# A quantised gated layer: row maxima turned by VectorE and ordered by DMAs instead of by TensorE

## Chip, core and metric

The kernel runs on one core of one Trainium2 chip. The metric is the device time of one execution in microseconds (us), lower is better. Three runs of the kernel before took 1527.66, 1527.86 and 1530.12 us; the median is 1527.86 us.

## What is computed

`x` is 64 x 128 tokens of 512 features, all float32.

```python
scale = cond @ norm_w.T + 1.0
h = x * (scale[:, None, :] * rsqrt(mean(x * x) + EPS))
u = h @ up_w.T                                  # up_w: 4096 x 512
val, gate = split(u, 2)                         # 2048 each
h = val * gelu(gate, approximate=False)
s = 127.0 / clip(max(abs(h), axis=-1), 1e-05)   # one per token
hq = clip(round(h * s), -128, 127) / s
y = hq @ ternary(down_w).T                      # down_w: 512 x 2048
return y + x
```

The part that the change touches is `max(abs(h), axis=-1)`: one maximum over 2048 hidden features for every token.

## The kernel before

**Tiling.** The 8192 tokens are taken in 16 groups of 512 (`TG = 4` tiles of 128). In a group the hidden activations are held with features on the 128 partitions and tokens along the row, so that a token's maximum lies across partitions. A group has 8 units (`NU`), each for 2 x 128 value and gate features. A unit is seven products of 12 matmuls each (float16 high and low parts, after Winograd's form of Strassen's scheme), issued by `unit` in the order V1, V2, T2, T3, T1, T4, G2; they signal `p1_ready`, `p2_ready`, `p6_ready`, `p7_ready`, `p5_ready`, `p4_ready` and `p3_ready`. Between the products ScalarE copies the first (`copy_p1`), the third (`copy_u2`) and the fourth (`copy_p7`) out of PSUM; VectorE adds (`value1`, `gate2`, `value2`), ScalarE takes the two Gelus, and VectorE multiplies (`glu2`, `glu1`). ScalarE then takes magnitudes (`magnitude`) and VectorE folds them into `runmax2` (`max_step`).

**Down stage.** TensorE runs its program in a written order: eight units of group g, then `down(g - 1)`, the quantised product of the group before (four tiles i = 0 to 3 of 16 matmuls, 512 wide). Behind tile 1 of it `turn_max(g)` turns four 128 x 128 float32 blocks of `runmax2` into PSUM (`stat_ps`), VectorE reduces them to one maximum per token and makes the factor `stok` (`token_scales`), and behind tile 2 `spread_scales(g)` spreads the factors over the partitions by four more turns. VectorE multiplies and rounds (`quant_scale`, `quant_round`) unit by unit during the next group. `add_residual` drains each tile of `down`.

**Order on VectorE.** `group(g)` holds its work beside the eight units and `between(g)` its work beside the down stage. In unit 0 there stand `quant_round(g-1, 0)`, `value1`, `gate2`, `quant_scale(g-1, 1)`, `value2`, `glu2`; `glu1` of a unit stands at the head of the next one.

**Order on ScalarE.** Unit 1 holds `copy_p1`, `magnitude` of unit 0 (which waits for `glu1` of unit 0), the two squares of `square_pair` for the rows of the group after, and then `copy_u2`, for which TensorE waits before its fifth product (`pe.wait_ge(u2_copied, n + 1)`). The last group has no `square_pair`.

**The first two groups.** While group 0 is computed the weights are prepared, and there is no down stage between group 0 and group 1. In group 1 (`special=True`) `turn_max(0)` stands in unit 0 behind the third product and `spread_scales(0)` behind the fifth, and VectorE takes `token_scales(0)` behind `value1` and `quant_scale(0, 0)`, `quant_round(0, 0)` behind `gate2`, with the small `weight_mean` before `glu2`.

**DMA.** All transfers of the kernel before are issued by SyncE, in a written order.

Of the kernel before, what the change touches and what calls it, by code (L numbers as in the profile page):

```python
# [5 lines left out]
F32 = mybir.dt.float32  # L6
# [7 lines left out]
P = 128  # L14
# [26 lines left out]
def bass_bitlinear_glu_kernel(  # L41
# [28 lines left out]
    scale_dram = nc.dram_tensor("scale_scratch", [NBATCH, D], F32).ap()  # L70

    with ExitStack() as ctx:
# [38 lines left out]
        sundo = sb("sundo", [P, 1], F32)  # L111
        mtok = sb("mtok", [P, TG], F32)
# [121 lines left out]
        maxT_ready = sem("maxT_ready")  # L234
        mraw_ready = sem("mraw_ready")
# [336 lines left out]
        def _(act):  # L572
# [72 lines left out]
            def magnitude(g, u):  # L645
                n = g * NU + u
                act.wait_ge(h1_ready, n + 1)
                act.wait_ge(h2_ready, n + 1)
                src = h_pair(u).rearrange("p (j s n) -> p s j n", j=2, s=2)
                if u == 0:  # L650
                    if not isinstance(g, int) or g > 0:
                        act.wait_ge(maxT_ready, g)
                    act.activation(runmax2[:, :, :, :], src, ACT.Abs).then_inc(abs_ready, 1)  # L653
                else:
                    dst = tcd[:, :, :].rearrange("p s (j n) -> p s j n", j=2)
                    act.activation(dst, src, ACT.Abs).then_inc(abs_ready, 1)  # L656
# [10 lines left out]
            def gelu1(g, u):  # L667
                n = g * NU + u
                act.wait_ge(p3_ready, n + 1)
                if not isinstance(n, int) or n > 0:  # L670
                    act.wait_ge(h1_ready, n)
                max_taken(g, u)
                act.activation(td, f_ps[u % 2], ACT.Gelu, scale=unscale[:, u, 1:2]).then_inc(gelu1_ready, 1)  # L673

# [116 lines left out]
            magnitude(0, NU - 1)  # L791

            def group(g, more, rounding=False):
# [25 lines left out]
                if more:  # L819
                    high_sums(g + 1, 1)  # L820

# [17 lines left out]
        def _(dve):  # L839
# [76 lines left out]

            def quant_scale(g, u):
                dve.wait_ge(sbc_ready, g + 1)
                dve.tensor_tensor(two(h_pair(u)), two(h_pair(u)),  # L919
                                  stat_ps.unsqueeze(1).to_broadcast([P, 2, NT]), ALU.mult).then_inc(hscaled, 1)  # L920
# [8 lines left out]
            def token_scales(g):  # L929
                dve.wait_ge(maxT_ready, g + 1)  # L930
                dve.tensor_reduce(mtok[:, :], stat_ps.rearrange("p (i f) -> p i f", i=TG), AX_X,
                                  ALU.max).then_inc(mraw_ready, 1)
# [151 lines left out]
            fold_max(0)  # L1084

# [36 lines left out]
            def between(g, more=True):  # L1122
                add_residual(g - 1, 0, down_ps[0])
                add_residual(g - 1, 1, down_ps[1])
                token_scales(g)
                add_residual(g - 1, 2, down_ps[0])
                quant_scale(g, 0)
                if not more:
                    quant_round(g, 0, q_last)
                    quant_scale(g, 1)  # L1130
# [3 lines left out]
            def group(g, more):  # L1134

                for u in range(NU):
# [3 lines left out]
                    quant_round(g - 1, u, q)  # L1140
                    if u > 0:
                        max_step(g, u - 1)
                    value1(n, u)
                    if more:
                        tile_of_unit(g, u)
                    gate2(n, u)
                    if u < NU - 1:
                        quant_scale(g - 1, u + 1)
# [15 lines left out]
            between(G - 1, False)  # L1164
# [8 lines left out]
        def _(pe):  # L1173
# [55 lines left out]
            def unit(g, u, par, preparing=False, special=False):  # L1229
# [34 lines left out]
                if special and u == 0:  # L1264
                    turn_max(0)
# [20 lines left out]
                if special and u == 0:  # L1286
                    spread_scales(0)
# [18 lines left out]
            def turn_max(g):  # L1306
                pe.wait_ge(max_ready, g + 1)
# [11 lines left out]
            def down(g):  # L1319
# [3 lines left out]
                for i in range(TG):  # L1323
# [7 lines left out]
                    if i == 1:  # L1331
                        turn_max(g + 1)
                    if i == 2:
                        spread_scales(g + 1)
# [99 lines left out]
```

## Time and profile before

| | us |
|---|---|
| median of three runs | 1527.86 |
| profiled execution | 1527.22 |
| its span | 1525.4 |
| TensorE matmuls busy | 1461.1 (96%) |
| VectorE busy | 1003.3 (66%) |
| ScalarE busy | 706.0 (46%) |
| GpSimd busy | 332.1 (22%) |
| four turns of `runmax2`, 16 times: matmuls busy | 9.7 |

Lines of the profile name an engine (PE is TensorE, DVE VectorE, ACT ScalarE, POOL GpSimd, SPq SyncE's queue), a line of the kernel, the operation and what it writes and reads. A matmul's modelled end overlaps the start of the next one, so distances on TensorE are read from start to start. Matmuls and turns are recorded on the lines of their helpers: L1201 is `product`, L1328 `down`, L1175 `turn`.

### The profile page before, as it was taken

The page shows a single profiled execution, that of the slowest core. Times are in us where ns is not written, and L with a number is a line of the kernel's source. Part 1 is how long each engine was busy: PE and PEld are TensorE (multiplying, and loading weights), DVE is VectorE, ACT ScalarE, POOL GpSimd, SP SyncE. Part 2 cuts the span into 40 slices and gives each one's busy share as a digit, 9 for nine tenths or more (in the row PEclk, how much of TensorE's full clock was granted, in tenths as well). Part 3 has the DMA queues.
Part 4 walks back from the last instruction along what each step waited for, and adds up shares of the span by engine and source line. Part 5 has one row for each costly group of instructions (what it writes and reads, how often), then busy time and mean ns, then how long its engine had stood idle before and what let it go on. Part 6 is the DMA issues. An engine that isn't in the chain of part 4 may idle for free.

```text
span 1525.4 us, 30598 instructions
## 1 busy us (share of the span) xinstructions
PE 1461.1 (96%) x12133; PEld 1205.1 (79%) x12164; DVE 1003.3 (66%) x1348; ACT 706.0 (46%) x1149; POOL 332.1 (22%) x390
## 2 busy tenths in 40 slices
PE   5797799999999999999999999999999999999997
PEld 3686687887878788887878788787878878787883
DVE  5587477676757667665766766575776757576566
ACT  5576464553534355353435434353544535354342
POOL 4476012121121212012121201212221122222000
PEclk9899899999999999999999999999999999999999
DMA  4274896656666565766555475665557566555623
GB/s 145 103 223 167 306 242 181 205 168 194 187 186 178 163 208 149 208 192 181 183 163 191 149 225 184 173 189 164 183 156 221 183 189 197 144 180 156 197 105 83
DMA packets 175972, 274.57 MB, mean 180 GB/s; under 512 B 125296, under 2 KB 125872, under 8 KB 158448
## 3 DMA queue, kind: packets, MB, share of 16 engines
q1 hardware_dynamic: 175856, 272.83, 59.3%
q8 instruction: 96, 1.57, 0.4%
q14 instruction: 20, 0.16, 0.0%
HBM read 215.78 MB, written 27.39 MB: 159 GB/s over the span
## 4 chain that ended last, share of the span: by engine, by line
issue 70%; POOL 15%; PE 10%; DMA 2%; DVE 1%; ACT 1%; SPq 1%; POOLq 0%; DVEq 0%; ACTq 0%
PE banks L1201 7%; POOL xs L534 3%; PE banks L1328 2%; POOL ssum L526 2%; POOL ssum L528 2%; POOL ssum L518 1%; POOL rstd L485 1%; POOL xs L524 1%; POOL ssum L519 1%; POOL tmpw L509 1%; DMA wwin<-ws_scratch 1%; POOL stage L492 1%; POOL xs L521 1%; POOL tmpw L499 1%; PE banks L1392 0%
## 5 line engine op out<-in xcount | busy, mean ns | idle before, releaser
L1201 PE MATMUL banks<-hT,wwin 128*128 128x256 f16 x7680 | 871.7, 274 | 36.0 <-ACT ta L630 20.2
L1201 PEld LDWEIGHTS banks<-hT,wwin 128*128 128x128 f16 x7680 | 752.7, 98 | 130.7 <-issue 21.0
L1201 PE MATMUL banks<-hT,wres 128*128 128x256 f16 x3072 | 361.9, 275 | 3.9 <-DVE wres L859 3.9
L1201 PEld LDWEIGHTS banks<-hT,wres 128*128 128x128 f16 x3072 | 302.7, 99 | 44.0 <-DVE hT L1021 4.3
L880 DVE TENSOR_TENSOR tcd<-banks,tcd 128x512 f32<-128x512 f32 x128 | 88.5, 691 | 224.1 <-PE banks L1201 224.1
L910 DVE TENSOR_TENSOR runmax<-tcd,runmax 128x1024 f32<-128x1024 f32 x112 | 141.1, 1260 | 112.6 <-ACT tcd L656 112.6
L1328 PE MATMUL banks<-tern,q 128*128 128x512 bf16 x930 | 210.5, 379 | 1.6
L630 ACT COPY ta<-banks 128x512 f32<-128x512 f32 x128 | 74.9, 585 | 218.1 <-PE banks L1201 218.1
L1328 PEld LDWEIGHTS banks<-tern,q 128*128 128x128 bf16 x960 | 93.9, 98 | 103.4
L919 DVE TENSOR_TENSOR h<-h,banks 128x1024 f32<-128x1024 f32 x128 | 154.8, 1211 | 0.0
L665 ACT ACTIVATE tcd<-tcd,unscale 128x512 f32<-128x512 f32 x128 | 92.4, 722 | 133.9 <-DVE tcd L880 132.3
L673 ACT ACTIVATE tcd<-banks,unscale 128x512 f32<-128x512 f32 x128 | 88.0, 687 | 138.9 <-PE banks L1201 138.5
L656 ACT ACTIVATE tcd<-h 128x1024 f32<-128x1024 f32 x112 | 118.6, 1059 | 29.9 <-DVE h L900 29.9
L636 ACT COPY tb<-banks 128x512 f32<-128x512 f32 x128 | 74.4, 581 | 112.6 <-PE banks L1201 112.6
L661 ACT COPY tcd<-banks 128x512 f32<-128x512 f32 x128 | 74.9, 585 | 100.7 <-PE banks L1201 91.8
L479 POOL TENSOR_TENSOR msq<-ssq,rms_consts 128x2 f32<-128x2 f32 x32 | 6.2, 195 | 519.2 <-ACT ssum L578 519.2
L894 DVE SCALAR_TENSOR_TENSOR h<-tb,unscale,tcd 128x512 f32<-128x512 f32 x128 | 103.2, 806 | 17.1 <-ACT tcd L665 0.7
L900 DVE SCALAR_TENSOR_TENSOR h<-ta,unscale,tcd 128x512 f32<-128x512 f32 x128 | 104.3, 815 | 4.3 <-ACT tcd L673 0.6
L875 DVE TENSOR_TENSOR ta<-banks,ta 128x512 f32<-128x512 f32 x128 | 87.7, 685 | 25.3 <-ACT runmax L653 13.7
L534 POOL TENSOR_TENSOR xs<-ssum,xs 128x512 f16<-128x512 f32 x60 | 70.1, 1189 | 153.6 <-ACT xs L599 153.6
L952 DVE SCALAR_TENSOR_TENSOR xres<-banks,ctok,xres 128x512 f32<-128x512 f32 x64 | 47.7, 749 | 78.8 <-PE banks L1328 74.9
L885 DVE TENSOR_TENSOR tb<-banks,tb 128x512 f32<-128x512 f32 x128 | 87.7, 685 | 10.4 <-PE banks L1201 10.4
(111 smaller groups left out, 859.5 us busy)
## 6 DMA issues: line engine op xcount, KB each, us to landing
wwin<-ws_scratch SPq DMA_DIRECT2D x120, 1280.0 KB, 5.7
xres<-in_x_dram SPq DMA_DIRECT2D x68, 256.0 KB, 7.1
out_dram<-xres SPq DMA_DIRECT2D x128, 128.0 KB, 2.4
xin<-in_x_dram SPq DMA_DIRECT2D x60, 256.0 KB, 4.1
ws_scratch<-wwin SPq DMA_DIRECT2D x8, 1280.0 KB, 7.4
stage<-in_L_cond_up_w_dram SPq DMA_DIRECT2D x16, 512.0 KB, 5.3
sc<-scale_scratch SPq DMA_DIRECT2D x60, 128.0 KB, 3.7
q<-in_L_cond_down_w_dram SPq DMA_DIRECT2D x5, 1024.0 KB, 8.2
```

What stands on the lines that cost most here:

```text
L534: pool.tensor_tensor(xs[:, 2 * i:2 * i + 2, 1, :], ssum[:, 2 * i:2 * i + 2, :], xs[:, 2 * i:2 * i + 2, 0, :], ALU.subtract).then_inc(lo_re ...
L656: act.activation(dst, src, ACT.Abs).then_inc(abs_ready, 1)
L665: act.activation(tc, tc, ACT.Gelu, scale=unscale[:, u, 1:2]).then_inc(gelu2_ready, 1)
L673: act.activation(td, f_ps[u % 2], ACT.Gelu, scale=unscale[:, u, 1:2]).then_inc(gelu1_ready, 1)
L875: dve.tensor_tensor(t, v_ps, t, ALU.add).then_inc(val1_ready, 1)
L880: dve.tensor_tensor(tc, f_ps[u % 2], tc, ALU.add).then_inc(gate2_ready, 1)
L894: dve.scalar_tensor_tensor(out=h_half(u, 1), in0=two(tb[:, :]), scalar=unscale[:, u, 0:1], in1=two(tc), op0=ALU.mult, op1=ALU.mult).then_i ...
L900: dve.scalar_tensor_tensor(out=h_half(u, 0), in0=two(ta[:, u % 2, :]), scalar=unscale[:, u, 0:1], in1=two(td), op0=ALU.mult, op1=ALU.mult) ...
L910: dve.tensor_tensor(rm, tcd[:, :, :], rm, ALU.max).then_inc(maxstep, 1)
L919: dve.tensor_tensor(two(h_pair(u)), two(h_pair(u)), stat_ps.unsqueeze(1).to_broadcast([P, 2, NT]), ALU.mult).then_inc(hscaled, 1)
L1201: last = pe.matmul(ps[:, jj * TH:(jj + 1) * TH], wtile(u, w, w_part, jj, k), hT[:, par, a, a_part, k, :], start=fresh and first, stop=jj = ...
L1328: last = pe.matmul(down_ps[i % 2], q[:, k * NT + i * P:k * NT + (i + 1) * P], tern[:, k * D:(k + 1) * D], start=k == 0, stop=k == NF - 1)
```

## The change

Except for the last group, the maxima no longer pass through TensorE. VectorE turns each half of `runmax2` in 32 x 32 blocks behind the first residual sum (two transposes of 128 x 256 float32) and reduces the blocks (two reductions) into `mpart`, 128 x 4 x 4. ScalarE stores `mpart` to DRAM by four DMAs in pieces of 16 bytes, waits until they have landed, and loads the four parts of every token into `mquad` by one DMA. `token_scales` waits for that load; it and the spreading of the factors move from the down stage into unit 0 of the next group, where group 1 had them before: `spread_scales(g - 1)` behind the fifth product, `quant_scale(g - 1, 0)` and `quant_round(g - 1, 0)` behind `gate2`. For group 0 `turn_blocks(0)` follows `fold_max(0)`, and `order_max(0)` stands on ScalarE behind `magnitude(0, 7)` and ahead of `copy_p1` of group 1. The last group keeps the way through TensorE (`between_last`).

```diff
@@ line 68 @@
     downw_t = down_w.rearrange("(t p) f -> t p f", p=P)
     ws_dram = nc.dram_tensor("ws_scratch", [NU, P, STREAM * BLK], F16).ap()
     scale_dram = nc.dram_tensor("scale_scratch", [NBATCH, D], F32).ap()
+    max_dram = nc.dram_tensor("max_scratch", [4, 4, 32, TG], F32).ap()
 
     with ExitStack() as ctx:
         def sb(name, shape, dt):
@@ line 109 @@
         spow = sb("spow", [P, 1], F32)
         sinv = sb("sinv", [P, 1], F32)
         sundo = sb("sundo", [P, 1], F32)
+        mpart = sb("mpart", [P, 4, TG], F32)
+        mquad = sb("mquad", [P, 4, TG], F32)
         mtok = sb("mtok", [P, TG], F32)
         minv = sb("minv", [P, TG], F32)
         stok = sb("stok", [P, TG], F32)
@@ line 232 @@
         maxstep = sem("maxstep")
         max_ready = sem("max_ready")
         maxT_ready = sem("maxT_ready")
         mraw_ready = sem("mraw_ready")
         mtok_ready = sem("mtok_ready")
         minv_ready = sem("minv_ready")
@@ line 649 @@
                 src = h_pair(u).rearrange("p (j s n) -> p s j n", j=2, s=2)
                 if u == 0:
                     if not isinstance(g, int) or g > 0:
-                        act.wait_ge(maxT_ready, g)
+                        act.wait_ge(mpart_ready, 2 * g)
                     act.activation(runmax2[:, :, :, :], src, ACT.Abs).then_inc(abs_ready, 1)
                 else:
                     dst = tcd[:, :, :].rearrange("p s (j n) -> p s j n", j=2)
@@ line 671 @@
                     act.wait_ge(h1_ready, n)
                 max_taken(g, u)
                 act.activation(td, f_ps[u % 2], ACT.Gelu, scale=unscale[:, u, 1:2]).then_inc(gelu1_ready, 1)
+
+            def order_max(g):
+
+                act.wait_ge(mpart_ready, 2 * g + 2)
+                for c in range(4):
+                    act.dma_start(max_dram[c].rearrange("b t i -> t b i"),
+                                  mpart[c * 32:(c + 1) * 32, :, :]).then_inc(mpart_stored, 16)
+                act.wait_ge(mpart_stored, 64 * (g + 1))
+                act.dma_start(mquad[:, :, :], max_dram.rearrange("c b t i -> (b t) c i")).then_inc(mquad_loaded, 16)
 
             def sum_magnitudes(t):
                 act.wait_ge(rawsum_loaded[t % 2], 16 * (t // 2 + 1))
@@ line 789 @@
                 if c == 7:
                     sum_magnitudes(3)
             magnitude(0, NU - 1)
+            order_max(0)
 
             def group(g, more, rounding=False):
 
@@ line 818 @@
                 magnitude(g, NU - 1)
                 if more:
                     high_sums(g + 1, 1)
+                    order_max(g)
 
             group(1, True, True)
             with act.Fori(0, 6) as r:
@@ line 914 @@
                 dve.tensor_tensor(runmax2[:, :, 0, :], runmax2[:, :, 0, :], runmax2[:, :, 1, :],
                                   ALU.max).then_inc(max_ready, 1)
 
+            def turn_blocks(g):
+
+                for s in range(2):
+                    dve.wait_ge(max_ready, g + 1)
+                    dve.transpose(runmax2[:, s, 1, :], runmax2[:, s, 0, :]).then_inc(blocks_turned, 1)
+                dve.wait_ge(blocks_turned, 2 * g + 2)
+                for s in range(2):
+                    dve.tensor_reduce(mpart[:, :, 2 * s:2 * s + 2].rearrange("p b i -> p i b"),
+                                      runmax2[:, s, 1, :].rearrange("p (i b n) -> p i b n", i=2, b=4), AX_X,
+                                      ALU.max).then_inc(mpart_ready, 1)
+
             def quant_scale(g, u):
                 dve.wait_ge(sbc_ready, g + 1)
                 dve.tensor_tensor(two(h_pair(u)), two(h_pair(u)),
@@ line 926 @@
                 dve.tensor_scalar(dst[:, 2 * u * NT:(2 * u + 2) * NT], h_pair(u), ROUND, ROUND, ALU.add,
                                   ALU.subtract).then_inc(q_ready, 1)
 
-            def token_scales(g):
-                dve.wait_ge(maxT_ready, g + 1)
-                dve.tensor_reduce(mtok[:, :], stat_ps.rearrange("p (i f) -> p i f", i=TG), AX_X,
-                                  ALU.max).then_inc(mraw_ready, 1)
+            def token_scales(g, last=False):
+                if last:
+                    dve.wait_ge(maxT_ready, 1)
+                    dve.tensor_reduce(mtok[:, :], stat_ps.rearrange("p (i f) -> p i f", i=TG), AX_X,
+                                      ALU.max).then_inc(mraw_ready, 1)
+                else:
+                    dve.wait_ge(mquad_loaded, 16 * g + 16)
+                    dve.tensor_reduce(mtok[:, :], mquad[:, :, :].rearrange("p c i -> p i c"), AX_X,
+                                      ALU.max).then_inc(mraw_ready, 1)
                 dve.wait_ge(mraw_ready, g + 1)
                 dve.tensor_scalar(mtok[:, :], mtok[:, :], CLIP, None, ALU.max).then_inc(mtok_ready, 1)
                 dve.wait_ge(mtok_ready, g + 1)
@@ line 1082 @@
             glu1(NU - 1, NU - 1)
             max_step(0, NU - 1)
             fold_max(0)
+            turn_blocks(0)
 
             def tile_of_unit(g, u):
 
@@ line 1119 @@
             fold_max(1)
             output_scales(0)
 
-            def between(g, more=True):
+            def between(g):
+                add_residual(g - 1, 0, down_ps[0])
+                turn_blocks(g)
+                add_residual(g - 1, 1, down_ps[1])
+                add_residual(g - 1, 2, down_ps[0])
+                add_residual(g - 1, 3, down_ps[1])
+
+            def between_last(g):
                 add_residual(g - 1, 0, down_ps[0])
                 add_residual(g - 1, 1, down_ps[1])
-                token_scales(g)
+                token_scales(g, True)
                 add_residual(g - 1, 2, down_ps[0])
                 quant_scale(g, 0)
-                if not more:
-                    quant_round(g, 0, q_last)
-                    quant_scale(g, 1)
+                quant_round(g, 0, q_last)
+                quant_scale(g, 1)
                 add_residual(g - 1, 3, down_ps[1])
                 output_scales(g)
 
@@ line 1137 @@
                     n = g * NU + u
                     if u > 0:
                         glu1(n - 1, u - 1)
-                    quant_round(g - 1, u, q)
-                    if u > 0:
+                        quant_round(g - 1, u, q)
                         max_step(g, u - 1)
+                    else:
+                        token_scales(g - 1)
                     value1(n, u)
+                    if u == 0:
+                        output_scales(g - 1)
                     if more:
                         tile_of_unit(g, u)
                     gate2(n, u)
+                    if u == 0:
+                        quant_scale(g - 1, 0)
+                        quant_round(g - 1, 0, q)
                     if u < NU - 1:
                         quant_scale(g - 1, u + 1)
                     value2(n, u)
@@ line 1161 @@
             group(G - 2, True)
             between(G - 2)
             group(G - 1, False)
-            between(G - 1, False)
+            between_last(G - 1)
             for u in range(2, NU):
                 quant_scale(G - 1, u)
                 if u % 2 == 0:
@@ line 1261 @@
                     pe.wait_ge(ws_loaded[u % 2], 16 * (4 * g - 4 + u // 2 + 1))
                 pe.wait_ge(p1_copied, n + 1)
                 product(ps, u, T2, S2, par, False).then_inc(p6_ready, 1)
-                if special and u == 0:
-                    turn_max(0)
                 turn_behind(2)
 
                 if n > 0:
@@ line 1283 @@
                     ready_block(u, T1)
                 pe.wait_ge(u2_copied, n + 1)
                 product(ps, u, T1, S1, par, False).then_inc(p5_ready, 1)
-                if special and u == 0:
-                    spread_scales(0)
+                if g > 0 and u == 0:
+                    spread_scales(g - 1)
                 turn_behind(4)
 
                 if u == 0:
@@ line 1303 @@
                 product(ps, u, G2, S4, par, False).then_inc(p3_ready, 1)
                 turn_behind(6)
 
-            def turn_max(g):
-                pe.wait_ge(max_ready, g + 1)
+            def turn_max():
+                pe.wait_ge(max_ready, G)
                 for i in range(TG):
                     last = turn(stat_ps[:, i * P:(i + 1) * P], runmax2[:, i // 2, 0, (i % 2) * P:(i % 2 + 1) * P],
                                 ident[:, :])
@@ line 1328 @@
                         last = pe.matmul(down_ps[i % 2], q[:, k * NT + i * P:k * NT + (i + 1) * P],
                                          tern[:, k * D:(k + 1) * D], start=k == 0, stop=k == NF - 1)
                     last.then_inc(down_ready, 1)
-                    if i == 1:
-                        turn_max(g + 1)
-                    if i == 2:
-                        spread_scales(g + 1)
+                    if g == G - 2 and i == 1:
+                        turn_max()
+                    if g == G - 2 and i == 2:
+                        spread_scales(G - 1)
 
             pe.wait_ge(consts_ready, 1)
             pe.wait_ge(nw_loaded, 32)
```

## Rows read from the trace of the kernel before

**Rows 1.** The page, part 1: busy time, share, instructions.

```profile
PE 1461.1 (96%) x12133; PEld 1205.1 (79%) x12164; DVE 1003.3 (66%) x1348; ACT 706.0 (46%) x1149; POOL 332.1 (22%) x390
```

**Rows 2.** Stretches: busy time of each engine, granted clock, DMA share, GB/s.

```profile
603.24:691.98 88.74, 88.11 (x742) 72.88 (x744) 58.42 (x78) 39.53 (x65) 17.32 (x23) 1.00 0.63 181
176.00:182.00 6.00, 6.00 (x58) 5.45 (x56) 4.42 (x8) 1.73 (x3) 0.00 (x0) 1.00 1.01 428
```

**Rows 3.** Waits of TensorE from 256 to 1490: total, times, longest (us).

```profile
PE banks L1201 <- DMA wwin<-ws_scratch: 4.5, 5, 1.7
```

**Rows 4.** Timeline of one down stage: start, duration (us), engine, line, idle before.

```profile
603.24 6.85 PE L1328 MATMUL banks<-tern,q 128*128 128x512 bf16 x31
...
607.56 0.69 DVE L914 TENSOR_TENSOR runmax<-runmax 128x512 f32<-128x512 f32 x1
...
608.17 0.75 DVE L952 SCALAR_TENSOR_TENSOR xres<-banks,ctok,xres 128x512 f32<-128x512 f32 x1
...
609.93 0.60 PE L1175 MATMUL banks<-ident,runmax 128*128 128x128 f32 x4
...
610.37 3.62 PE L1328 MATMUL banks<-tern,q 128*128 128x512 bf16 x15
...
613.82 0.60 PE L1175 MATMUL banks<-ident,stok 128*128 128x128 f32 x4
...
617.71 2.78 PE L1201 MATMUL banks<-hT,wres 128*128 128x256 f16 x24
...
619.30 0.58 ACT L630 COPY ta<-banks 128x512 f32<-128x512 f32 x1 [10.55 <-PE banks L1201]
...
626.88 1.36 PE L1201 MATMUL banks<-hT,wres 128*128 128x256 f16 x11
```

**Rows 5.** Timeline of group 1, units 0 and 1.

```profile
171.93 1.23 DVE L910 TENSOR_TENSOR runmax<-tcd,runmax 128x1024 f32<-128x1024 f32 x1 [10.93 <-ACT tcd L656]
...
172.51 2.72 PE L1201 MATMUL banks<-hT,wwin 128*128 128x256 f16 x12 [10.44 <-ACT ta L630]
173.19 0.69 DVE L914 TENSOR_TENSOR runmax<-runmax 128x512 f32<-128x512 f32 x1
...
178.32 0.60 PE L1175 MATMUL banks<-ident,stok 128*128 128x128 f32 x4
178.52 0.69 DVE L880 TENSOR_TENSOR tcd<-banks,tcd 128x512 f32<-128x512 f32 x1 [1.45 <-PE banks L1201]
...
179.13 1.21 DVE L919 TENSOR_TENSOR h<-h,banks 128x1024 f32<-128x1024 f32 x1
...
182.12 0.68 DVE L885 TENSOR_TENSOR tb<-banks,tb 128x512 f32<-128x512 f32 x1
...
183.03 0.74 DVE L894 SCALAR_TENSOR_TENSOR h<-tb,unscale,tcd 128x512 f32<-128x512 f32 x1
...
184.47 1.06 ACT L653 ACTIVATE runmax<-h 128x1024 f32<-128x1024 f32 x1 [1.00 <-DVE h L900]
...
186.86 0.56 ACT L636 COPY tb<-banks 128x512 f32<-128x512 f32 x1
...
187.48 4.10 PE L1201 MATMUL banks<-hT,wwin 128*128 128x256 f16 x36 [0.70 <-ACT tb L636]
```

**Rows 6.** Timeline of unit 0 of the group of rows 4.

```profile
626.20 0.68 DVE L885 TENSOR_TENSOR tb<-banks,tb 128x512 f32<-128x512 f32 x1
...
627.02 0.75 DVE L894 SCALAR_TENSOR_TENSOR h<-tb,unscale,tcd 128x512 f32<-128x512 f32 x1
```

**Rows 7.** Groups by line: busy us, mean ns.

```profile
L934 DVE TENSOR_SCALAR mtok<-mtok 128x4 f32<-128x4 f32 x16 | 2.7, 170 | 0.6
```

**Rows 8.** Stores of line 363: issue (ns), landing (us), each min/median/max.

```profile
L363 SPq DMA_DIRECT2D out_dram<-xres x128: 466/597/1487, 262.9 to 1522.7; - x128
...
DMA to landing us min/median/max: 2.2/2.4/3.7
```

**Rows 9.** Loads of line 315: landing (us), min/median/max.

```profile
DMA to landing us min/median/max: 3.5/4.8/8.8
```

More of the change, by code:

```diff
@@ L234, in bass_bitlinear_glu_kernel @@
         maxT_ready = sem("maxT_ready")
+        blocks_turned = sem("blocks_turned")
+        mpart_ready = sem("mpart_ready")
+        mpart_stored = sem("mpart_stored")
+        mquad_loaded = sem("mquad_loaded")
         mraw_ready = sem("mraw_ready")
```

## The prediction, on record before the changed kernel was run

> **What bounds the kernel now.** I read the page first. TensorE's matmuls are busy for 96% of the span and VectorE and ScalarE for 66% and 46% [rows 1]. One steady group (rows 2, first line) lasts 88.74 us with 88.11 of them busy at a granted clock of 1.00. The waits of TensorE over the steady part come next: all that the view lists is 4.5 us in five waits for weight loads [rows 3]. So in groups 2 to 15 TensorE is the path: what it no longer does comes off the time, and what holds it is added. The timelines of a down stage and of group 1 [rows 4, 5] give the prices. Group 1 matters most, since its first unit already runs in the order that the change gives to every group.
>
> **The turns that go.** In a down stage the turns of `runmax2` start at 609.93 and the next product at 610.37 [rows 4]: 0.44 us on TensorE. Fifteen of the sixteen sets go (the last group keeps its own): 15 x 0.44 = 6.6 us off. The turns of `stok` only move, from the down stage into unit 0 of the next group, and cost their 0.44 us in either place.
>
> **VectorE's new work in the down stage.** Two transposes and two reductions of 256 elements. The trace has neither kind at that length, so I bound them. A 128 x 1024 operation takes 1.23 us and a 128 x 512 one 0.69 [rows 5], which is 0.54 us per 512 elements over a fixed 0.15; 256 elements give 0.42 (an estimate). Lower end 0.17, the 128 x 4 operation of rows 7; upper end 0.69, as for 512. I take 0.42, with starts 0.34 apart. In steady groups `fold_max` starts at 607.56 and the first residual sum at 608.17 for 0.75 us [rows 4], so the four new operations end near 610.5 (609.5 to 611.6). The second residual sum becomes ready at 609.93, where tile 1 ends, and is needed before tile 3, 3.45 us after the turns' old place, near 613.4: no cost.
>
> **The way through DRAM, steady groups.** ScalarE is idle for 10.55 us before its copy at 619.30 [rows 4], and this covers the DMAs. No row shows a DMA of ScalarE; nearest are SyncE's stores (issue 0.466 / 0.597 / 1.487 us, landing 2.2 / 2.4 / 3.7) [rows 8] and its loads from DRAM (3.5 / 4.8 / 8.8) [rows 9]. Four issues at 0.6 from 610.5: the last starts at 612.3, has landed at 614.7; the load is issued by 615.3 and lands at 619.5. The maxima of 16 elements, clip, reciprocal and factor are four operations of about 0.2 us each with their semaphores [rows 7], so `stok` is there near 620.4. What is needed when: with 0.88 us of turns out of the down stage, unit 0 starts at 617.71 - 0.88 = 616.83. A unit of seven products lasts 626.88 - 617.71 = 9.17, so 1.31 each. ScalarE's first copy can start at 619.30 - 0.88 = 618.42 and may be 0.4 later; the factors are needed at the end of the fifth product, 616.83 + 6.55 = 623.38. Slack 3 us on both. By the slowest store rows (issue 1.487, landing 3.7) ScalarE would be free at 610.5 + 4.46 + 3.7 + 1.49 = 620.2, 1.4 too late. I take zero.
>
> A plain copy that turns data by its access pattern is 19 times slower than the transposing DMA, says the Trainium skill (VectorE: DVE Perf Modes, section "The three transpose paths"), where the destination's innermost stride is large. Here the pieces stay whole, 16 bytes each, and only their order changes; no run here shows such a copy yet. If the rule held, it would be the late route among the rivals.
>
> **The same way in front of group 1.** Here no down stage covers it. TensorE's third product of group 1 starts at 172.51, after 10.44 us of waiting for ScalarE's copy of the first one [rows 5]. The change puts `order_max(0)` ahead of that copy. `fold_max` starts at 173.19 and takes 0.69; one operation that reads the one ahead waits 0.14 (182.12 + 0.68 to the start of the next in the plain order, 626.20 + 0.68 to 627.02 [rows 6]). So: transposes from 174.02 to 174.78, reductions to 175.65, four issues with the last starting at 177.5, landed at 179.9, the load's issue 0.6, the copy of 0.56 and 0.06 to TensorE: 181.1. The third product starts 181.1 - 172.51 = 8.6 us later. Low end with issue 0.466 and landing 2.2: 7.9 us. High end with 1.487 and 3.7: 13.4 us. The sixteen DMA engines are busy for all of the stretch from 176 to 182 (share 1.01 at 428 GB/s [rows 2]), which leans to the high side; I take 8.6. The factors: load issued at 179.9, landed 184.7, `stok` at 185.6, against the fifth product's end at 181.1 + (178.32 - 172.51) - 0.5 = 186.4: hidden by 0.8.
>
> HBM's part of a DMA's latency is 0.2 us on average and 2 us at high load, says the Trainium skill (DMA: Bandwidth & Descriptors, section "Latency and other measured facts"). If the full stretch above counts as high load, the wait for the stores would be an estimated 1.8 us longer and the sum 1.8 to 3.6 us higher.
>
> **The moved tail of unit 0, and unit 1.** Before, `quant_scale(g, 0)` ran in the down stage and `quant_round(g, 0)` at the head of unit 0. Now both stand between `gate2` and `quant_scale(g, 1)`, so `value2`, `glu2` and `glu1` come later, and with them ScalarE's `magnitude` of unit 0, the two squares behind it, and `copy_u2` of unit 1, for which TensorE waits. Group 1 shows what this gives [rows 5]. The fifth product of unit 0 ends at 178.32 (the turns start), `gate2` 178.52, first `quant_scale` 179.13, `value2` 182.12, `glu2` 183.03, the magnitude 184.47, `copy_u2` 186.86, and the fifth product of unit 1 starts at 187.48, behind a wait for that copy: 9.16 us from end to start. Without a wait it is 0.44 for the turns and six products at 1.31, 8.30. Group 1 has the small `weight_mean` between `value2` and `glu2`: 0.91 between their starts, against 0.82 in a plain unit [rows 6]. That leaves 9.07 against 8.30, a loss of 0.77 us per group. It comes in groups 2 to 14, thirteen times; group 1 has it already, and the last group has no squares (1.6 us), which ends it. 13 x 0.77 = 10.0 us. Bounds: 0.5 if the chain packs tighter, 0.86 as group 1 reads: 6.5 to 11.2 us. Behind this wait VectorE sits idle until the fifth product of unit 1 ends, so it doesn't pile up.
>
> **Sum**, against the profiled execution's 1527.22: - 6.6 + 10.0 + 8.6 = +12.0, 1539.2 us. The median of the runs lies 0.6 above that execution, so 1539.8.
>
> **The rivals.**
> 1. *The way through DRAM is late in every group.* For it: eight 2 KB-row DMAs and three other kinds are issued in the same stretch, and pieces of 16 bytes have no row. Against: the stores in just that stretch land in 2.4 us. Price: with the load landing after 8.8 instead of 4.8 us, `stok` is at 624.4, 1.0 late, in 14 groups: 1539.8 + 14 = 1554.
> 2. *Not slower: ScalarE's chain in unit 1 holds nothing.* One mechanism, in unit 1, priced at 10.0 us; it decides when the chain from the fifth product of unit 0 is under 8.3 us instead of 9.07, for instance because group 1's own loads and weight work stretched it there. Time 1539.8 - 10.0 = 1529.8, 0.13% above before. Against: every operation in that chain has its plain length in rows 5.
> 3. *Only the turns count:* as rival 2, and ScalarE's hold ahead of group 1 costs nothing. 1527.9 - 6.6 = 1521.3. It needs four issues, a landing and one more issue to fit where TensorE is already waiting.
>
> **Chances.** Forecast 0.67, late route 0.2, rival 2 0.1, rival 3 0.03. The forecast's own range adds its bounds: low 1527.9 - 6.6 + 6.5 + 7.9 = 1535.7, high 1527.9 - 6.6 + 11.2 + 13.4 = 1545.9. The range goes up to 1555 to hold most of rival 1, and a little down, to 1534; rivals 2 and 3 are left out. No change is what lies within 0.2% (3 us), about what a measurement of this kernel can tell. Faster 0.03, same 0.08 (rival 2, and some of its neighbours), slower 0.89.
>
> **What would show it.** Right: four turns fewer in each down stage; in unit 1 of groups 2 to 14 a new wait of TensorE for `copy_u2` of 0.6 to 0.8 us; the third product of group 1 near 181 behind a wait for `copy_p1` of about 19 us; no wait of TensorE at the turns of `stok`. Wrong: no waits for `copy_u2` outside group 1 (rival 2), or waits at the turns of `stok` or for `copy_p1` of unit 0 in each group (rival 1).

## The result and the profile after

The changed kernel takes 1553.58 us (median of four runs, 1547.35 to 1554.91) beside 1528.2 us for the kernel before: a ratio of 1.0156, 95% interval 1.0127 to 1.0184. The profiled execution took 1553.72 us, 26.5 us more than that of before. The forecast was slower by 12 us, so the sign came out as said and the size did not. The time lies inside the stated range, but by luck: the forecast's own sum ended at 1545.9, and the range reached 1555 only to hold a rival (late in every group) that came true in one group of fourteen.

The page of the changed kernel, first the busy times, then the DMA queues (packets, MB, share of the sixteen engines):

```profile
PE 1459.9 (94%) x12104; PEld 1193.4 (77%) x12104; DVE 1015.0 (65%) x1408; ACT 707.4 (46%) x1149; POOL 332.2 (21%) x390
...
q1 hardware_dynamic: 175856, 272.83, 57.9%
q10 hardware_dynamic: 16560, 0.25, 0.6%
```

TensorE is busy for 1.2 us less, in a span that is 26.4 us longer: the time went into waits. (The 6.6 us of turns do not show in full in the busy time, in part because each new wait leaves 0.16 us of the modelled end of a matmul uncovered, which counts as busy.) The second dynamic queue is ScalarE's. It carries 0.25 MB in 16,560 packets and takes 0.6% of the DMA engines, so their own load isn't what the kernel pays for.

The waits of TensorE from 256 us to the end (total, times, longest), which answer to [rows 3]:

```profile
PE banks L1248 <- ACT tb L643: 8.0, 13, 0.7
PE banks L1248 <- DMA wwin<-ws_scratch: 7.2, 10, 1.2
PE banks L1248 <- ACT ta L637: 1.2, 1, 1.2
```

The thirteen waits for `tb` (`copy_u2`) are new. The waits for weight loads were five with 4.5 us and are ten with 7.2. Only one wait is for `ta`, ScalarE's first copy of a unit.

The timeline in front of group 1 answers to the first rows of [rows 5]:

```profile
176.20 0.69 DVE L932 TENSOR_TENSOR runmax<-runmax 128x512 f32<-128x512 f32 x1
176.93 0.77 DVE L939 STREAM_TRANSPOSE runmax<-runmax 128x256 f32<-128x256 f32 x2
177.73 0.75 DVE L942 TENSOR_REDUCE mpart<-runmax 128x8 f32<-128x256 f32 x2
178.51 1.81 ACTq L686 DMA_DIRECT2D max_scratch<-mpart  x4
188.28 0.39 ACTq L689 DMA_DIRECT2D mquad<-max_scratch  x1
188.76 0.59 ACT L637 COPY ta<-banks 128x512 f32<-128x512 f32 x1 [13.85 <-DMA max_scratch<-mpart]
...
189.49 4.15 PE L1248 MATMUL banks<-hT,wwin 128*128 128x256 f16 x24 [26.92 <-ACT ta L637]
```

`fold_max` starts at 176.20. VectorE's four operations end by 178.5. ScalarE issues its four stores in 1.81 us, and then nothing happens on it until 188.28, when they have landed and it can issue the load. The third product starts at 189.49, 13.29 us after `fold_max` started. The forecast had 7.9 for that distance. What SyncE had issued just ahead of those stores:

```profile
173.99 0.33 SPq L425 DMA_DIRECT2D stage<-in_L_cond_down_w_dram  x1
174.37 0.42 SPq L359 DMA_DIRECT2D wwin<-ws_scratch  x1
174.85 0.42 SPq L425 DMA_DIRECT2D stage<-in_L_cond_down_w_dram  x1
175.31 0.69 SPq L425 DMA_DIRECT2D q<-in_L_cond_down_w_dram  x1
```

These are three loads of 1 MB and one of 1.25 MB.

A steady group (the one whose down stage starts at 714.75):

```profile
722.14 2.45 ACTq L686 DMA_DIRECT2D max_scratch<-mpart  x4
...
728.71 0.39 ACTq L689 DMA_DIRECT2D mquad<-max_scratch  x1
...
730.16 0.59 ACT L637 COPY ta<-banks 128x512 f32<-128x512 f32 x1 [10.01 <-PE banks L1248]
...
732.26 0.18 DVE L965 TENSOR_REDUCE mtok<-mquad 128x4 f32<-128x16 f32 x1 [2.74 <-DMA mquad<-max_scratch]
...
735.12 0.60 PE L1222 MATMUL banks<-ident,stok 128*128 128x128 f32 x4
...
743.58 0.57 ACT L643 COPY tb<-banks 128x512 f32<-128x512 f32 x1
...
744.20 1.05 PE L1248 MATMUL banks<-hT,wwin 128*128 128x256 f16 x8 [0.62 <-ACT tb L643]
```

The same way is hidden here. The stores go out at 722.14 and have landed before 728.71; ScalarE's next copy, at 730.16, is not held; from the end of the load's issue, 729.10, 1.1 us of the forecast's 3 us of slack are left. The load's wait ends at 732.26 on VectorE, and the turns of `stok` start at 735.12 without waiting. Then the moved tail shows: from 735.12, the end of the fifth product of unit 0, to the fifth product of unit 1 at 744.20 it is 9.08 us, where 8.30 would do.

### The profile page after: what moved, and what is told of

Read it like the earlier page. It is cut to its first block, busy times and chain, and to the rows that moved or that the text cites. A ratio compares the mean times of both kernels' runs of the same rounds, so it can differ in the third digit from the quotient of the medians.

```text
span 1551.8 us, 30704 instructions
## 1 busy us (share of the span) xinstructions
PE 1459.9 (94%) x12104; PEld 1193.4 (77%) x12104; DVE 1015.0 (65%) x1408; ACT 707.4 (46%) x1149; POOL 332.2 (21%) x390
## 3 DMA queue, kind: packets, MB, share of 16 engines
q10 hardware_dynamic: 16560, 0.25, 0.6%
## 4 chain that ended last, share of the span: by engine, by line
issue 66%; PE 15%; POOL 14%; DVE 1%; DMA 1%; ACT 1%; POOLq 0%; SPq 0%; DVEq 0%; ACTq 0%
PE banks L1248 11%; POOL xs L541 3%; PE banks L1373 3%; POOL ssum L533 2%; POOL ssum L535 1%; POOL ssum L525 1%; POOL rstd L492 1%; POOL xs L531 1%; POOL ssum L526 1%; PE banks L1222 1%; POOL tmpw L516 1%; POOL stage L499 1%; DMA wwin<-ws_scratch 1%; POOL tmpw L506 0%; PE banks L1437 0%
```

## What the time consists of

Distances on TensorE are start to start. A wait as the profile lists it starts at the modelled end of a matmul and comes out 0.16 us shorter than the shift of the starts (0.62 against 0.78 at 744.20), so 0.16 is added per listed wait.

| term | forecast, us | in the two profiles, us |
|---|---|---|
| third product of group 1 held | +8.6 | +14.0 (13.29 + 0.68, since before it started 0.68 ahead of `fold_max`) |
| `fold_max(0)` itself later, 173.19 to 176.20 | 0 | +3.0 |
| fifteen sets of turns | -6.6 | -6.6 |
| wait for `copy_u2`, thirteen times | +10.0 (0.77 each) | +10.1 (0.78 each) |
| waits for weight loads | 0 | +3.5 (7.2 + 1.6, less 4.5 + 0.8) |
| ScalarE's first copy late, once, in group 2 | 0 | +1.4 |
| sum | +12.0 | +25.4 of 26.4 in the span |

The starts of the down stages bear this out. Group 1's starts at 250.91 before and at 267.45 after, 16.5 us later, which is 14.0 + 3.0 less one set of turns. From there to the down stage of group 15 it is 1238.1 us before and 1247.8 after, 9.6 more, where the other terms add up to 8.8; the rest of the open 1.0 us stands behind it.

## The experiments

Each experiment is compared with runs of the kernel before on its own chip. The medians of that kernel were 1530.13 us (group 0 through TensorE, quiet stores, moved tail, squares late), 1530.76 us (hold added, squares of the kernel before, both repairs, DMAs added) and 1528.9 us (the three kernels with the earlier load). In each expectation "theory A" is the account that I held to be right.

### Group 0 through TensorE

```diff
             magnitude(0, NU - 1)
-            order_max(0)
...
-            turn_blocks(0)
...
                 product(ps, u, T2, S2, par, False).then_inc(p6_ready, 1)
+                if special and u == 0:
+                    turn_max(0)
```

(with the semaphore counts of the other groups lowered by one)

> The changed kernel, but the maxima of group 0 go through TensorE as before (turns behind the third product of group 1); groups 1 to 14 keep the way through DRAM. Theory A (more than half of the loss is ScalarE's hold ahead of group 1, where the four stores took 8.4 us to land): the third product of group 1 starts near 172 to 175 instead of 189.5, the time is 1553.6 - 14 = 1539.6 us, or 1536.6 if the 3 us by which that stretch already began later belong to the change too. Theory B (the loss lies in the steady groups: moved tail, late weight loads): the time falls by the forecast's 8.6 us at most, 1545 us.

Measured: 1538.79 us (1536.17 to 1540.12), ratio 1.0051, interval 1.0034 to 1.0068. The third product of group 1:

```profile
172.26 2.72 PE L1249 MATMUL banks<-hT,wwin 128*128 128x256 f16 x12 [11.11 <-ACT ta L637]
```

It is back where it was before [rows 5], 14.8 us of the whole time with it. The remaining loss of some 8.7 us lies in the steady groups: the waits for `copy_u2` stay (13 with 8.2 us), and so do those for weights (9 with 8.1 us). Theory A holds: the hold ahead of group 1 with the later start of that stretch is the larger part of the loss.

### The stores with nothing queued ahead of them

```diff
             sp.wait_ge(asum_ready, KD)
             sp.wait_ge(wT_ready, 7 * NU)
+            sp.wait_ge(mpart_stored, 64)
             load_raw(0)
```

> The changed kernel, but SyncE waits until ScalarE's four stores of group 0 have landed before it issues the next loads (down-weights and unit 1's weights, 4.3 MB together). Theory A (the stores of 16 bytes stand behind those loads in the DMA engines): the stores land 2.5 to 3.5 us after their issue instead of 8.4, the third product of group 1 starts 5 us earlier relative to fold_max, 1548.5 us, less whatever the later loads cost in group 1 (up to 4 us back, seen as ScalarE or TensorE waiting for those loads). Rival (first DMA of ScalarE's queue, or 16-byte pieces, cost 8 us whatever is in flight): landing stays at 8 us and the time at 1553 us or above.

Measured: 1544.46 us (1541.09 to 1551.79), ratio 1.0077, interval 1.0056 to 1.0099. The profiled execution was the slowest of these, 1551.79 us; its timeline:

```profile
175.56 0.69 DVE L933 TENSOR_TENSOR runmax<-runmax 128x512 f32<-128x512 f32 x1
...
177.88 1.79 ACTq L687 DMA_DIRECT2D max_scratch<-mpart  x4
181.75 0.42 ACTq L690 DMA_DIRECT2D mquad<-max_scratch  x1
...
183.00 5.14 PE L1249 MATMUL banks<-hT,wwin 128*128 128x256 f16 x24 [19.50 <-ACT ta L638]
...
187.27 0.18 DVE L966 TENSOR_REDUCE mtok<-mquad 128x4 f32<-128x16 f32 x1 [3.56 <-DMA mquad<-max_scratch]
```

Same stores, same queue, same pieces of 16 bytes, first use of ScalarE's queue in both: issued from 177.88, landed before 181.75. From `fold_max` to the third product it is 7.44 us instead of 13.29, and 7.9 was forecast. So the 5.9 us between come of the four loads of SyncE shown above, all issued in the 4.5 us before the stores. The rival (first use, or the small pieces as such) is out. The loads now run beside `mquad`'s load, which is waited for until 187.27.

Most of it is given back within group 1: the third product starts 6.5 us sooner than in the changed kernel (183.00 and 189.49), the down stage of group 1 only 1.8 us (265.61 and 267.45). Weights are late once (a wait of 2.4 us), one wait for `copy_u2` is 0.7 us longer, and the two products behind the hold take 4.97 us at a granted clock of 0.51, nearly all at the lower level (1.2 GHz), where in the changed kernel they took 3.99 us at 0.64, the second of them mostly at 2.4 GHz. In both TensorE had stood idle through the hold. The median fell by 9 us, more than this profile shows; single executions of the kernels with this hold lie 8 to 15 us apart, and I rest the size of the landing on the timeline. What quiet stores are worth in the whole time is not shown more closely than that.

### The hold added to the kernel before

```diff
             magnitude(0, NU - 1)
+            order_max(0)        # stores zeros, loads them back, nothing reads them
```

> The kernel before with the same five DMAs once, on ScalarE between magnitude(0, 7) and copy_p1 of group 1, storing zeros that nothing reads; ScalarE waits until the stores have landed. No transposes and nothing moved. Theory A (loaded queue): the stores are issued at 172 to 174, land 8 us after the last issue behind SyncE's 4.3 MB, and the third product of group 1 starts near 183 instead of 172.5: +10 us. If the stretch ahead of it is also 3 us later (fold_max at 176 instead of 173), the presence of these DMAs in the program shifts it by a way not yet known; if not, the 3 us are of the single executions.

Measured: 1543.25 us (1537.57 to 1548.32), ratio 1.0092, interval 1.0065 to 1.0119.

```profile
170.43 2.02 ACTq L689 DMA_DIRECT2D max_scratch<-mpart  x3
...
172.48 0.65 ACTq L689 DMA_DIRECT2D max_scratch<-mpart  x1
...
174.58 0.69 DVE L934 TENSOR_TENSOR runmax<-runmax 128x512 f32<-128x512 f32 x1
178.79 0.40 ACTq L692 DMA_DIRECT2D mquad<-max_scratch  x1
...
180.01 2.72 PE L1221 MATMUL banks<-hT,wwin 128*128 128x256 f16 x12 [17.12 <-ACT ta L638]
```

Here the stores need not wait for VectorE and go out from 170.43, ahead of most of SyncE's loads. The last, issued at 172.48, is seen as landed at 178.79, and the third product starts at 180.01: 3 us sooner than the 183 that I expected. Three of the four stores were ahead of SyncE's four loads, issued from 172.37 on. The last had one load ahead of it and three issued in the 1.2 us behind it, and still took 6.3 us to land. One store is thin ground, but it says that what is issued right behind a store can delay it too.

The kernel loses 12.5 us with nothing but five DMAs of 2 and 8 KB, because ScalarE waits in place. In its profile the third product is 7.5 us later than in the kernel before (of which `fold_max` itself is 1.4), and a wait for weights of 3.5 us follows in group 1, where the kernel before has none.

### The moved tail alone

```diff
+                    else:
+                        token_scales(g - 1)
...
+                    if u == 0:
+                        quant_scale(g - 1, 0)
+                        quant_round(g - 1, 0, q)
```

(on the kernel before: turns of `runmax2` in the down stage as ever, no DMAs of ScalarE, `spread_scales(g - 1)` in unit 0)

> The kernel before with the moved tail alone: maxima turned by TensorE in the down stage as before, but token_scales, the spreading of the factors and quant_scale/quant_round of unit 0 stand in unit 0 of the next group. No transposes of VectorE, no DMAs of ScalarE. Theory A (the chain to copy_u2 in unit 1 costs 0.78 us in groups 2 to 14, whatever way the maxima take): +10.1 us, 1538.3 us, thirteen waits for copy_u2 of 0.62 us as the profile counts them. Rival (the wait comes of the DMAs or of VectorE's new work): 1528 us and no such waits. Waits for weight loads in unit 6: about 5 as before if they are of the run and not of the tail, about 10 if the moved tail brings them.

Measured: 1540.62 us (1536.13 to 1542.03), ratio 1.0062, interval 1.0044 to 1.0081, 10.5 us above the kernel before by the medians and 9.5 by the ratio, where 10.1 were expected. Its waits of TensorE from 256 us on:

```profile
PE banks L1209 <- ACT tb L636: 7.7, 13, 0.7
PE banks L1209 <- DMA wwin<-ws_scratch: 4.3, 6, 1.5
```

Thirteen waits for `copy_u2` with no DMA of ScalarE and no transpose in the kernel: the chain is the cause, as theory A says.

### The squares out of that chain

```diff
-                        if u in (1, 6):
+                        if u == 6 or (rounding and u == 1):
                             square_pair(g + 1, u // 6)
...
                     copy_p7(g, u)
                     if more:
+                        if u == 1 and not rounding:
+                            square_pair(g + 1, 0)
```

> The changed kernel with one thing moved on ScalarE: in unit 1 of groups 2 to 14 the two squares stand behind copy_p7 instead of ahead of copy_u2. Theory A (the wait of 0.78 us is the chain glu1, magnitude, squares, copy_u2): without 1.6 us of squares in it the chain ends 0.8 us before it is needed, the waits for copy_u2 outside group 1 vanish, 1553.6 - 10.1 = 1543.5 us. Rival (the squares only change places and hold gelu2, then the third last product, instead): no gain or under 3 us, with a new wait of TensorE for gate2 or gelu1 in unit 1 or 2.

Measured: 1543.73 us (1538.15 to 1552.87), ratio 1.0083, interval 1.0046 to 1.0121. Waits from 256 us on:

```profile
PE banks L1250 <- DMA wwin<-ws_scratch: 8.3, 6, 3.2
PE banks L1250 <- ACT ta L637: 1.1, 1, 1.1
```

No wait for `copy_u2` is left, and none for a Gelu's product has come in its place. The median is 9.9 us under the changed kernel's, where 10.1 were expected. The same edit on the kernel before is the control:

> The kernel before with the squares of unit 1 behind copy_p7 in groups 2 to 14. It has no wait for copy_u2 outside group 1. Theory A: no change, within 1 us of the kernel before. Rival (the squares' place itself gives or costs time, by the preparation of the next rows coming 1.6 us later): the waits for weight loads in unit 6 change, by 2 us or more either way.

Measured: 1530.92 us, ratio 1.0000, interval 0.9985 to 1.0014, and in its profile

```profile
PE banks L1203 <- DMA wwin<-ws_scratch: 2.8, 5, 1.1
```

so the place of the squares is worth nothing by itself; it repairs the moved tail only.

### Both repairs

> The changed kernel with both repairs: group 0's maxima through TensorE, and in groups 2 to 14 the squares of unit 1 behind copy_p7. Theory A (the hold ahead of group 1 and the chain to copy_u2 are the two large terms, the rest is small): 1538.8 (group 0 through TensorE alone) less 13 x 0.78 = 10.1, 1528.7 us, between 1 us under and 2 us over the kernel before run beside it, although 15 - 1 = 14 sets of turns (6.2 us) are gone: the gain is eaten by about 3.5 us of added waits for weight loads and 1.3 us of ScalarE coming late once in group 2. Rival (the extra weight-load waits were chance): 4 to 6 us faster than before.

Measured: 1525.52 us (1519.8 to 1529.88, 12 runs), ratio 0.9971, interval 0.9956 to 0.9986.

```profile
PE banks L1251 <- DMA wwin<-ws_scratch: 7.3, 9, 1.4
...
PE banks L1251 <- ACT ta L637: 0.6, 1, 0.6
```

This is faster than before by 5.2 us by the medians and 4.4 by the ratio, better than my 1528.7 and within the rival's 4 to 6. Yet the rival's reason does not hold: the waits for weights are still 7.3 us in nine places. Against group 0 through TensorE alone the squares are worth 13.3 us by the medians, 3 more than thirteen waits of 0.78 explain; the two were timed on different chips, and these 3 us stay open.

### Are those waits of ScalarE's DMAs?

```diff
                     high_sums(g + 1, 1)
+                    order_max(g)        # zeros; the maxima go through TensorE as before
```

> The kernel before with ScalarE's five DMAs per group added in groups 1 to 14 at the place where the change has them (behind high_sums), storing a tile of zeros and loading it back; nothing reads the result, and the maxima go through TensorE as before. Theory A (the DMAs in the down stages lengthen the other transfers, and this brings the 3 us of extra waits for weight loads in unit 6): +2.5 to +4 us, seven or more waits for weight loads from 256 us on with 7 us in all. Rival (chance or other causes): same as before within 1 us, about five such waits with 4.5 us.

Measured: 1531.05 us, ratio 0.9999, interval 0.9981 to 1.0017.

```profile
PE banks L1221 <- DMA wwin<-ws_scratch: 3.8, 7, 1.2
```

The 56 stores and 14 loads are free where ScalarE is idle, and as issued here they don't bring the waits for weights. But here they need not wait for VectorE and go out sooner than in the change. In the group whose down stage starts at 606.72:

```profile
611.32 0.32 ACTq L689 DMA_DIRECT2D max_scratch<-mpart  x1
...
614.13 1.97 SPq L349 DMA_TRANSPOSE hT<-xs  x1
```

The stores are 2.8 us ahead of SyncE's transposing DMA; in the changed kernel both are issued at once (722.14 and 722.15). They land in 1.9 us (median) instead of 3.6. So my theory is refuted only for DMAs issued at this earlier moment; that the same DMAs beside SyncE's transpose and row loads bring the waits is not tested.

Over all profiles without the whole way through DRAM (before, tail alone, squares, DMAs alone, hold alone) these waits come to 2.8 to 5.7 us, in the five with it to 7.2 to 8.3, one execution each. Neither the moved tail nor the DMAs alone bring them, and what in the combination does stays open.

### The weight load of unit 6 issued earlier

The waits all stand in unit 6, whose load SyncE issues behind two loads of rows and two of scales. The edit puts it ahead of them, in three kernels:

```diff
                             turn_sums(g + 1, 0, par)
+                            load_weights(n + 5, 5)
                             load_x(g + 1, 1)
```

(and not again at unit 5)

> The kernel before with one edit on SyncE in groups 2 to 14: the load of unit 6's weights is issued ahead of the two rows and two scales of the next group instead of behind them, 3.4 us earlier. Theory A (the waits for weight loads in unit 6 come of that late issue): they vanish, -4.5 to -5.3 us, 1525 to 1526 us. Rival (late rows hold the squares in unit 6 instead): no gain and a new wait for ScalarE in unit 6.

> Both repairs of the change (group 0 through TensorE, squares behind copy_p7) and unit 6's weight load issued ahead of the rows. Theory A: the 7.3 us of waits in nine places go with 0.16 us each not listed, 1525.5 - 8.7 = 1517 us. Against e9 this is 8 us less; by the fourteen sets of turns (6.2 us) less 13 x 0.09 and 0.6 for ScalarE late in group 2 it is 4.5 us less. Which of the two holds tells whether the extra waits for weights were all that kept e5_both from the gain of the turns.

> The changed kernel with the same edit on SyncE. Theory A: 7.2 us of waits in ten places go with 0.16 us each not listed, -8.8 us, 1544.8 us; the hold ahead of group 1 (14 us) and the thirteen waits for copy_u2 stay. Rival: the waits for copy_u2 or others take their place and the time stays near 1553.

Measured, on the kernel before: 1524.26 us, ratio 0.9973 (0.996 to 0.9987). On the change with both repairs: 1519.54 us (1518.83 to 1521.62), ratio 0.9947 (0.9931 to 0.9963), the fastest kernel of this case. On the changed kernel: 1547.7 us (1541.75 to 1550.55), ratio 1.0126 (1.0097 to 1.0154), 5.9 us under the changed kernel's median, not 8.8. The waits of TensorE from 256 us on, of the kernel before with the edit:

```profile
PE banks L1202 <- ACT tb L637: 1.2, 1, 1.2
```

of the repaired change with it:

```profile
PE banks L1252 <- ACT ta L638: 1.1, 2, 0.7
```

and of the changed kernel with it:

```profile
PE banks L1249 <- ACT tb L644: 10.9, 15, 1.4
PE banks L1249 <- ACT ta L638: 1.1, 1, 1.1
```

No wait for weights is left in any of them. In the third, two more waits for `copy_u2` have come (15 with 10.9 us instead of 13 with 8.0), so 3 us of the gain were given back. The repaired change lies 4.7 us under the kernel before when both have the edit. I had put 8 against 4.5. The medians rule out the 8, but their scatter does not tell 4.5 from the whole 6.2 of fourteen sets of turns. The two profiles do. Down stages of the repaired change with the edit:

```profile
867.22 13.98 PE L1379 MATMUL banks<-tern,q 128*128 128x512 bf16 x64
...
954.83 13.98 PE L1379 MATMUL banks<-tern,q 128*128 128x512 bf16 x64
```

A group without waits takes 87.61 us from down stage to down stage there, and 88.05 in the kernel before with the edit (870.36 to 958.41): 0.44 less, with no remains. From the first to the fifteenth down stage it is 1228.14 against 1234.35 us, 6.2 less.

## Why the prediction missed

**The hold ahead of group 1 was mis-sized, and this is the step that failed.** Every part of that chain was right within 0.6 us but one. I had four operations on VectorE ending 2.46 us after `fold_max` starts; they took 2.3 (0.42 us each estimated, 0.418 measured). Four issues took 1.8 us, not 2.4. The landing of the last store was taken as 2.4 us, SyncE's usual one [rows 8], with 3.7 as the upper end. It took 8.4, and the delay of the third product, 14.0 us, came out above even the high end of 13.4. The view of ScalarE's stores in the changed kernel (issue in ns, landing in us, min/median/max):

```profile
L686 ACTq DMA_DIRECT2D max_scratch<-mpart x60: 309/466/1328, 178.5 to 1436.2; - x60
...
DMA to landing us min/median/max: 1.4/3.6/8.4
```

There was a warning [rows 2]: the DMA engines were busy for all of 176 to 182. I wrote that this leans to the high side and then kept the mean. But the busy share alone does not tell: where the rows that I priced from were taken it is high too, 0.96 from 616 to 621 in the kernel before. What differs is how much was queued. A set of these stores in the kernel before:

```profile
262.89 5.36 SPq L363 DMA_DIRECT2D out_dram<-xres  x8
```

They follow two row loads and two scale loads, 0.75 MB together, and the load of 1.25 MB is issued behind the eighth, at 268.30. In front of group 1 it was 4.3 MB in 1.3 us. The quiet-stores run shows the whole distance at 7.4 us (forecast 7.9) once nothing is queued.

The Trainium skill says that DMAs of all engines run on the same sixteen DMA engines and interleave (DMA: Bandwidth & Descriptors, section "Issuing engines are not separate DMA queues"). The runs agree: another queue did not pass SyncE's, 8.4 us against some 2.5 for the same stores. The Trainium skill's figures for HBM's latency, 0.2 us on average and 2 us at high load (DMA: Bandwidth & Descriptors, section "Latency and other measured facts"), would have added an estimated 1.8 us to the wait for the stores; the trace has 6.0. The factor of 19 that the Trainium skill gives for plain copies that turn data by access pattern (VectorE: DVE Perf Modes, section "The three transpose paths") isn't seen here: with nothing queued these 16-byte pieces land in at most 2.5 us, where SyncE's plain stores take 2.4.

**The start of that stretch.** `fold_max` started 3.0 us later than before. In the profiles that have none of ScalarE's DMAs up to there it starts between 171.73 and 175.69; the latest is the kernel before with SyncE's edit, which differs from it only behind this stretch:

```profile
175.69 0.69 DVE L915 TENSOR_TENSOR runmax<-runmax 128x512 f32<-128x512 f32 x1
```

The five profiles with ScalarE's DMAs there have it at 174.58 to 176.20, 1.9 us later on average (175.5 and 173.6). In four of the five these DMAs come only behind `fold_max`. So the 3 us between the two profiles can be the scatter of single executions, and I count them as no effect of the change; an effect of 1 to 2 us is not excluded. With it set aside the two profiles differ by 23.4 us.

**The turns** gave what was said, 0.44 us a set (87.61 against 88.05 us a group, above).

**The moved tail** was priced at 0.77 us and measured 0.78, thirteen times. It was read off group 1 of the kernel before, which ran in the new order already; tail alone and late squares confirm cause and size.

**The way through DRAM in steady groups** was taken at zero, and was zero in all but one: in group 2 the stores, issued beside SyncE's transpose and row loads, had landed only at 283.97.

```profile
275.88 2.60 ACTq L686 DMA_DIRECT2D max_scratch<-mpart  x4
...
283.97 0.38 ACTq L689 DMA_DIRECT2D mquad<-max_scratch  x1
284.65 0.59 ACT L637 COPY ta<-banks 128x512 f32<-128x512 f32 x1 [12.00 <-DMA max_scratch<-mpart]
...
285.38 1.80 PE L1248 MATMUL banks<-hT,wwin 128*128 128x256 f16 x15 [1.23 <-ACT ta L637]
```

The landings in all groups have a median of 3.6 us, above the 2.4 that I took; in the steady group above 1.1 of the 3 us of slack that I gave ScalarE is left.

**The waits for weights** I didn't consider at all, a second step that failed: they stood at nothing without a reason. They were 5 before and are 10, +3.5 us, and their cause in the changed kernel is not settled.

**The rivals.** Rival 1 (late in every group) came true once in fourteen, and there it was ScalarE's copy that came late, not the factors that the rival had priced. Rivals 2 and 3 are out.

## What to carry to other kernels

A DMA that an engine waits for in place is priced by what is in flight while it is under way, so read which transfers are queued or issued in that very stretch, and not a median over the kernel. If the program has one place that already runs in the new order, it is the best price list for the rest: the cost of the moved tail came out of group 1 to 0.01 us. And a change of place can be repaired by its slack: two independent operations moved behind the copy that was waited for took 10 us off again.

## What the runs showed of the hardware

VectorE's 32 x 32 block transpose of 128 x 256 float32 costs as much as a reduction of that length: two in 0.77 us, and two reductions in 0.75. Four 2 KB stores landed within 2.5 us with nothing queued, and the last of them in 8.4 us with 4.3 MB of another engine's loads issued just before. Five small DMAs issued by ScalarE in an idle stretch cost nothing in time (ratio 0.9999, interval 0.9981 to 1.0017, for seventy of them), while the same five in a place where ScalarE has work behind them cost 12.5 us.
